# A two-block transformer tower: the first attention's units ordered by batch, with the second batch's norms, transposes and values placed between its first units

## What was changed

The units are ordered by batch first. Ahead of the loop only the 1024 tokens of batch 0 are normed, transposed and turned into values. The norms of batch 1 are made by VectorE in units 0 and 1 and by ScalarE in unit 2; its two groups of transposes and its eight blocks of values take ten further slots of the ring, two in each of units 3 to 7 (FILL). The square root of the norms is computed on VectorE by three Newton steps instead of on ScalarE, and the transposed norms are no longer scaled on the way out. Weights are loaded every 2 units, their low part is made on GpSimd, and the attention's bias is added in four pieces in units 12 to 18. The stores of the values go from ScalarE's queue to SyncE's, and the broadcast stores into QI and KI go into units 1 and 2. The core of the diff:

```diff
-        UNITS = [(b, p, odd) for p in range(PAIRS) for b in range(B) for odd in range(2)]
-        WG = 4
+        UNITS = [(b, p, odd) for b in range(B) for p in range(PAIRS) for odd in range(2)]
+        WG = 2
+        FILL = {}
+        for n, job in enumerate([("T", g) for g in range(2)] + [("V", t) for t in range(KB, TB)]):
+            FILL[3 + n // 2, 3 + n % 2 * 2] = job
...
                 if i == KB - 1 and u + 1 < NU:
                     RING1.append(("M", u + 1))
+                if (u, i) in FILL:
+                    RING1.append(FILL[u, i])
                 RING1.append(("C", u, i))
@@ SyncE
+            for t in range(4):
+                store_v(t)
             for u in range(2):
                 move_k(u)
                 move_q(u)
+            for t in range(4, KB):
+                store_v(t)
+            values_stored(0)
...
+                if v in (1, 2):
+                    dst, src = (QI, q2_of(0)[32:32 + D2]) if v == 1 else (KI, k2_of(0)[0:D2])
+                    sp.dma_start(...).then_inc(img_init, 16)
@@ GpSimd
+            def low_w(nth):
+                pool.wait_ge(wh_done, nth + 1)
+                nc.gpsimd.tensor_tensor(WL[:, :, :, :], WRAW[:, :, :, :], WH[:, :, :, :].bitcast(F32), ALU.subtract)\
+                    .then_inc(wl_done, 1)
...
+                    if i == 4 and (u + 3) % WG == 0 and u + 3 < NU:
+                        low_w((u + 3) // WG)
+                    if i == 5 and u in (12, 14, 16, 18):
+                        add_bias((u - 12) // 2)
@@ ScalarE, ahead of the loop
+            for g in range(2):
+                norm0(0, g, 2)
+            for g in range(2):
+                for c in range(2):
+                    x_high(0, g, c)
             high_w(0)
             for u in range(2):
                 for h in range(2):
                     high(u, h)
-            v_blocks(2)
-            v_blocks(3)
+            high_w(1)
+            for n in range(16):
+                copy_v(n)
@@ ScalarE, in the loop
+                    if (u, i) in FILL:
+                        kind, n = FILL[u, i]
+                        if kind == "T":
+                            for c in range(2):
+                                x_high(1, n, c)
+                        else:
+                            copy_v1(n)
...
+                    if (u, i) in ((2, 1), (2, 3)):
+                        norm0(1, i // 2, 4)
@@ VectorE
+            def ln_scale(j, b, g):
+                lo, hi = KB * b + 4 * g, KB * b + 4 * g + 4
+                sd, rs, nb = SD[:, j, lo:hi], RS[:, j, lo:hi], NB[:, j, lo:hi]
+                for t in range(lo, hi):
+                    note(nc.vector.bn_aggr(MV[:, j, t, :], STAT[:, j, t, :]))
+                dve.wait_ge(dve_step, cnt[0])
+                link(nc.vector.tensor_scalar(sd, MV[:, j, lo:hi, 1], LN[j][2], None, ALU.add))
+                link(nc.vector.tensor_scalar(rs.bitcast(I32), sd.bitcast(I32), 1, None, ALU.logical_shift_right))
+                link(nc.vector.tensor_scalar(rs.bitcast(I32), rs.bitcast(I32), -1, 0x5F3759DF, ALU.mult, ALU.add))
+                for _ in range(3):
+                    link(nc.vector.scalar_tensor_tensor(out=nb, in0=rs, scalar=-0.5, in1=rs, op0=ALU.mult, op1=ALU.mult))
+                    link(nc.vector.tensor_tensor(nb, nb, sd, ALU.mult))
+                    link(nc.vector.scalar_tensor_tensor(out=rs, in0=nb, scalar=1.5, in1=rs, op0=ALU.add, op1=ALU.mult))
...
             for u in range(NU):
                 for i in range(KB):
                     ...
-                    if i == 3 and (u + 3) % WG == 0 and u + 3 < NU:
-                        low_w((u + 3) // WG)
                     if i >= D_AT and u > 0:
                         recip(u - 1, i - D_AT)
+                    if (u, i) in ((0, 1), (0, 4)):
+                        ln_stats(0, 1, i // 4)
+                    if (u, i) in ((0, 3), (0, 5)):
+                        ln_scale(0, 1, i // 5)
+                    if (u, i) in ((0, 6), (0, 7)):
+                        token_norm(1, 0, i - 6)
+                    if (u, i) in ((1, 1), (1, 3)):
+                        token_norm(1, 1, i // 3)
+                    if (u, i) in ((1, 4), (1, 6)):
+                        ln_stats(1, 1, i // 6)
+                    if (u, i) in ((1, 5), (1, 7)):
+                        ln_scale(1, 1, i // 7)
+                    if (u, i) in FILL and FILL[u, i][0] == "T":
+                        for c in range(2):
+                            x_low0(1, FILL[u, i][1], c)
@@ TensorE
             for u in range(2):
                 for h in range(2):
                     a_job(u, h)
-            for n in range(16, 24):
+            for n in range(8):
                 v_tile(n)
             for i in range(KB):
-                v_tile(24 + i)
+                v_tile(8 + i)
                 b_job(i)
             m_job(0)
...
+                    if (u, i) in FILL:
+                        kind, n = FILL[u, i]
+                        for c in range(2):
+                            if kind == "T":
+                                transpose0(1, n, c)
+                            else:
+                                v_tile(2 * n + c)
                     c_job(u, i)
```

More of the change, by code:

```diff
@@ L56, in tower @@
         XC = sb("XC", [P, N], F32R)
+        with nc.sbuf_tensor("BIGR", [P, 12288], F32R) as BIGR:
+            pass
         BIG = sb("BIG", [P, 12288])
@@ L161, in tower @@
         VC = H * D1
[L162 to L166, removed]
+        WVR = BIG[:, 2048:2048 + 2 * VC]
+        WVH = [BIGR[:, 6144 + VC * i:6144 + VC * i + VC] for i in (0, 1)]
+        WVL = [BIGR[:, 6144 + VC * i:6144 + VC * i + VC] for i in (2, 3)]
+        VS = [[BIG[:, 3584 + VC * i:3584 + VC * i + VC] for i in range(3)],
+              [BIG[:, 9216 + VC * i:9216 + VC * i + VC] for i in range(2)]]
         WF1 = DRO[:, 0:2 * F]
@@ L211, in tower @@
         v_copied = sem("v_copied")
-        v_stored = [sem(f"v_stored{i}") for i in range(4)]
+        v_stored = [[sem(f"v_stored{b}{i}") for i in range(3 - b)] for b in range(B)]
+        ln_done = sem("ln_done")
+        rows_in = sem("rows_in")
+        n0_act = sem("n0_act")
+        n0_dve = sem("n0_dve")
+        tr0_done = sem("tr0_done")
+        xh0 = sem("xh0")
+        xl0 = sem("xl0")
+        bias_step = sem("bias_step")
         v1_in = [sem(f"v1_in{b}") for b in range(B)]
@@ L320, in tower, with t_bank @@
         AUX_NO = {key: k for k, key in enumerate(AUXJ)}
+        AUX_CNT = {key: k + 1 for k, key in enumerate(AUXJ)}
         def v_bank(n):
-            return PS[:, 4 + n % 3 if n < 16 else 2 + n % 2, 0:VC // 2]
+            t, half = n // 2, n % 2
+            return PS[:, 2 + half, 0:VC // 2] if t < KB else slot(RING1_NO["V", t])[:, half, 0:VC // 2]
+        def t_bank(b, g, c):
+            return PS[:, 2 * g + c, :] if b == 0 else slot(RING1_NO["T", g])[:, c, :]
         def aux_bank(key):
@@ L360, in _ @@
             sp.dma_start(WVR, a["wv"]).then_inc(wv_in, 16)
+            sp.dma_start(rows[:, :, :], a["rows"].partition_broadcast(P)).then_inc(rows_in, 16)
             for dst, src in [(identF[:, :], a["ident"]),
@@ L366, in _ @@
                              (WP2[:, 0, :, :].rearrange("p b c -> p (b c)"), a["wp2"]),
[L367 to L368 removed]
+                             (gw[:, :], a["gw"].partition_broadcast(P))]:
                 sp.dma_start(dst, src).then_inc(loads, 16)
@@ L386, in move_q, with store_v, values_stored @@
                 sp.dma_start(q2_of(u)[D1:P].bitcast(F32), q1_of(u)[0:D1].bitcast(F32)).then_inc(moved_q[u % 2], 16)
[L388 to L391, removed]
+            def store_v(t):
+                b = t // KB
+                i = t % KB % (3 - b)
+                sp.wait_ge(v_copied, 2 * t + 2 if t < KB else KB + t + 1)
+                sp.dma_start(VD[:, b, :, t % KB, :].rearrange("a p c -> p a c"), VS[b][i].rearrange("p (a c) -> p a c", a=PAIRS))\
+                    .then_inc(v_stored[b][i], 16)
+            def values_stored(b):
+                for i in range(3 - b):
+                    sp.wait_ge(v_stored[b][i], 16 * len(range(i, KB, 3 - b)))
+            sp.wait_ge(wh_done, 1)
+            sp.wait_ge(wl_done, 1)
+            sp.dma_start(WRAW[:, :, :, :].rearrange("p a b c -> p (a b c)"), a["w1"][UNITS[WG][1]]).then_inc(raw1, 16)
+            for t in range(4):
+                store_v(t)
             for u in range(2):
@@ L394, in _ @@
                 move_q(u)
-            for i in range(4):
-                sp.wait_ge(v_stored[i], 64)
+            for t in range(4, KB):
+                store_v(t)
+            values_stored(0)
             for g in range(2):
                 load_v(g)
+            sp.wait_ge(consts, 10)
             for v in range(NU):
[L400 to L407, removed]
+                if v == 10:
+                    values_stored(1)
                 if v % 2 == 0 and 2 <= v < NU - 2:
@@ L410, in _ @@
                     load_v(v // 2 + 1)
```

(143 more changed lines are left out.)

108 lines of the change are left out of this document (60 added, 48 removed).

## The computation

```python
h = tok_ref(x, mask)                       # one-hot conv + layer norm with gamma, beta
xn = layernorm(h)                          # eps 1e-5, no gain, no bias
qkv = xn @ qkv_w.T + qkv_b                 # 192 -> 3 * 768
scores = q @ k.T / 8;  attn = softmax(scores)   # per batch and head, 1024 x 1024
h = h + (attn @ v) @ proj_w.T + proj_b
h = h + second_block(layernorm(h))         # not touched
```

## Baseline

| What | Before |
|---|---|
| time, median of 3 runs (lowest to highest) | 1338.85 us (1333.7 to 1340.57) |
| the profiled execution: its time, its span | 1341.79 us, 1340.0 us |
| busy share of the span: PE, DVE, ACT, POOL | 84%, 65%, 48%, 35% |
| PE busy in 20-40, 40-60, 60-80, 80-100, 100-120 us | 3.83, 11.50, 10.76, 15.22, 13.87 us |
| granted clock of PE in those | 0.63, 0.60, 0.91, 0.83, 0.94 |
| 300-400 us, busy: PE, DVE, ACT, POOL | 94.48, 74.85, 47.64, 61.33 us; clock 1.00 |
| 740-780 us, busy: PE, DVE | 34.95, 21.88 us; clock 0.91 |
| DVE, one bn_stats of 128x192 / four of them | 357 ns / 1.13 us |
| DVE, one of the two steps of the token norm on four blocks | 1.41 us |

### Its profile

How to read it: one execution, slowest core, us unless ns; L and a number is a source line. 1 busy time by engine, 2 the same in 40 slices (tenths; PEclk the granted TensorE clock), 3 DMA queues, 4 the chain that set the end, 5 groups by cost and what they waited for, 6 DMA issues and landing times.

```text
span 1340.0 us, 14362 instructions
## 1 busy us (share of the span) xinstructions
PE 1126.7 (84%) x5388; PEld 609.3 (45%) x5388; DVE 875.4 (65%) x1318; ACT 648.0 (48%) x793; POOL 474.7 (35%) x224
## 2 busy tenths in 40 slices
PE   2568999999999999999999856877787777767998
PEld 2555544444444444444444644632222222225888
DVE  5655777777777687777775664578888887626000
ACT  2443545444544454445444133147777776754233
POOL 3122756665666566656667210040000000002400
PEclk8688999999999999999999978559999999997999
DMA  5943010111111101101110005701211211000000
GB/s 134 127 120 96 20 40 17 47 32 23 46 34 24 40 21 35 48 16 40 32 24 1 0 1 159 258 0 37 69 39 37 69 39 36 5 20 7 24 12 13
DMA packets 36097, 61.78 MB, mean 46 GB/s; under 512 B 8167, under 2 KB 22826, under 8 KB 35802
## 3 DMA queue, kind: packets, MB, share of 16 engines
q1 hardware_dynamic: 23484, 54.58, 15.3%
q10 hardware_dynamic: 12544, 6.29, 1.6%
HBM read 26.15 MB, written 20.45 MB: 35 GB/s over the span
## 4 chain that ended last, share of the span: by engine, by line
PE 59%; DVE 27%; ACT 5%; issue 5%; DMA 2%; SPq 1%; ACTq 0%; POOL 0%; DVEq 0%; POOLq 0%
PE PS L1216 9%; PE PS L1348 6%; DVE MC L887 6%; PE PS L1201 6%; PE PS L1167 6%; PE PS L1302 6%; DVE MC L987 5%; PE PS L1143 5%; PE PS L1202 4%; PE PS L1452 4%; DVE DRO L900 3%; PE PS L1415 3%; DVE MZ L891 2%; PE PS L1335 2%; PE PS L1265 2%
## 5 line engine op out<-in xcount | busy, mean ns | idle before, releaser
L540 POOL TENSOR_TENSOR PA<-PA 128x1024 f32<-128x1024 f32 x144 | 343.9, 2388 | 64.4 <-ACT PA L679 57.4
L887 DVE TENSOR_REDUCE MC<-PS 128x1 f32<-128x1024 f32 x192 | 234.0, 1219 | 123.8 <-PE PS L1167 122.1
L679 ACT ACTIVATE PA<-PS 128x1024 f32<-128x1024 f32 x192 | 195.6, 1026 | 220.5 <-PE PS L1202 219.9
L987 DVE TENSOR_REDUCE MC<-PS 128x1 f32<-128x512 f32 x384 | 247.1, 686 | 62.8 <-PE PS L1302 62.4
L732 ACT ACTIVATE PA<-PS 128x1024 f32<-128x1024 f32 x192 | 194.3, 1024 | 76.1 <-PE PS L1335 70.6
L1216 PE MATMUL PS<-PA,V 128*64 128x512 f32 x768 | 207.1, 617 | 17.6 <-ACT DRO L661 9.0
L1201 PE MATMUL PS<-QK 128*128 128x512 f32 x384 | 171.4, 446 | 0.0
L1302 PE MATMUL PS<-QK 64*128 64x512 f32 x384 | 105.6, 541 | 64.6 <-DVE MC L987 55.9
L1202 PE MATMUL PS<-QK 128*128 128x512 f32 x384 | 152.3, 397 | 0.0
L503 POOL COPY BIG<-BIG 128x256 f32<-128x256 f32 x12 | 4.8, 402 | 413.8 <-ACT BIG L613 413.8
L1201 PEld LDWEIGHTS PS<-QK 128*128 128x128 f32 x384 | 72.3, 188 | 144.2 <-issue 95.8
(11 more groups left out here) (158 smaller groups left out, 1385.4 us busy)
## 6 DMA issues: line engine op xcount, KB each, us to landing
QK<-QK SPq DMA_DIRECT2D x48, 256.0 KB, 2.8
VD<-BIG ACTq DMA_DIRECT2D x16, 384.0 KB, 3.1
V<-VD SPq DMA_DIRECT2D x12, 512.0 KB, 3.9
QK<-QI SPq DMA_DIRECT2D x12, 512.0 KB, 3.7
QK<-KI SPq DMA_DIRECT2D x12, 512.0 KB, 4.5
KI<-PA SPq DMA_DIRECT2D x12, 384.0 KB, 7.5
QI<-QK SPq DMA_DIRECT2D x6, 384.0 KB, 7.1
QI<-PA SPq DMA_DIRECT2D x6, 384.0 KB, 8.2
```

Source lines behind the costliest of these rows:

```text
L540: nc.gpsimd.tensor_tensor(psum_of(u), prob(g), psum_of(u), ALU.add).then_inc(psum_step, 1)
L679: nc.scalar.activation(prob(g).rearrange("p (x n) -> p x n", x=2), slot(k), ACT.Exp, scale=D1 ** -0.5)\
L887: nc.vector.tensor_reduce(MC[:, u % 2, i:i + 1], B1, AX.XY, ALU.max, negate=True).then_inc(rowmax, 1)
L987: nc.vector.tensor_reduce(MC2[:, n % 2, i, e, hh:hh + 1], PS[:, (2 * w + e) % 3, :], AX.X, ALU.max)\
```

## A guess before measuring

The first attention's exponentials were taken as TensorE-bound, the stretch ahead as a chain through VectorE, ScalarE, DMA and TensorE. Terms -36 + 17 + 5 + 6 - 5 = -13, taken as -18: 1321 us, 8 in 10 between 1303 and 1338.

## On the chip

Slower: a run takes 0.68% more time than it did.

The change makes the kernel slower: 1344.3 us (median of 10 runs, 1343.2 to 1349.64) against 1337.09 us (median of 10, 1332.77 to 1340.57); the ratio of the means (1345.8 and 1336.7 us) is 1.0068, 95% interval 1.0047 to 1.0089. The profiled execution took 1348.59 us with a span of 1346.7 us, against 1341.79 and 1340.0 us before. It is one of the longer ones: six of the ten runs lie at 1343 to 1345 us, four at 1347 to 1350 us. The profiled execution before is a long one too, 4.7 us above its median, so the two profiles differ by 6.7 us of span, close to the 7.2 us between the medians.

A forecast was written before the change was run, and what follows sets the result against it.

The forecast's parts named there:

- The stretch ahead of the loop: Before the first exponential: only two token groups prepared, projections start near 42 us, first exponential near 85 us; 36 us gained.
- The transposes and values on TensorE: In the loop: TensorE receives 80 value matmuls at 0.185 us and 16 transposes, 17 us together.
- bubbles in the ring of score tiles: In the loop: ten more ring slots cost 5 us of bubbles.
- VectorE's norms in units 0 and 1: Some 20 us of norms where VectorE has about a quarter free; bursts ahead of row maxima cost 6 us.
- the free quarter of VectorE's time: In units 0 and 1: VectorE has about a quarter of its time free for some 20 us of norms.
- Weights' low parts moved from VectorE to GpSimd: In the loop: low weights, 2.24 us each, leave VectorE and fewer row maxima come late; 5 us back.
- The step from the sum, -13 us, to -18 us: Whole kernel: terms sum to -13 us; -18 us taken as bubbles may hide in waits already there.
- The way to the slower side: Filled steps stop the ring, 3 us each for ten; VectorE 15 us behind in units 0 to 3; 1365 us.
- a stall of that place: Before unit 0's first projections: a 6.63 us VectorE stall on the way in the kernel before.

## Review

### Why the prediction was wrong

The prediction was a gain of 18 us, to 1321 us, and "faster" with 0.79. Measured was a loss of 7.2 us by the medians. In the two profiles the first exponential of the attention loop comes 33.1 us earlier, the loop takes 40.7 us longer, and the rest of the kernel 0.8 us less. The main cause of the slowdown is VectorE's norms of the second batch in the first two of the 24 units of the loop (units 0 and 1): they cost 22.2 us where 6 us were forecast, 17.5 us of it because they ran beside GpSimd's adds. Of the prediction's terms:

- **The stretch ahead of the loop, forecast 36 us shorter: right.** The first exponential came at 88.1 us instead of 121.2 us, 33 us. The projections began at 43.9 us (forecast 42), and with the four value stores ahead of the first move of K it took 5.3 us longer from there to the first row-maximum matmuls, 20.6 against 15.3 us (forecast 6).
- **The transposes and values on TensorE, forecast at 17 us, and bubbles in the ring of score tiles, 5 us: near in sum, by luck.** Measured were 9.6 us in the unit with the transposes and 11.4 us in the four with the values, 21 against 22 us. The split was not as thought. The eight value slots had no bubbles: TensorE idles 1.1 us in each of those four units, as before, and the three of the four units with nothing else changed rose by 3.1 to 3.3 us for 20 of them. The two groups of transposes cost 1.6 us, and 8.0 us of waiting with the clock that went with it: VectorE emptied their slot behind a row maximum, a split of the maxima and a reciprocal. With the slot emptied first, that unit took 28.0 instead of 36.0 us, and the kernel 1339.2 us.
- **VectorE's norms in units 0 and 1, forecast at 6 us: the step that failed, and the main cause of the measured slowdown.** They cost 22.2 us: with the norms left out, the two units took 48.3 us instead of 70.5 us and the kernel, in one execution, 1322.95 us. I had counted the free quarter of VectorE's time and the instructions at the durations of the stretch ahead of the loop. But in the loop GpSimd adds probabilities, 2.38 us each, for 61% of the time before and 49% in these two units after, and an instruction of the token norm's first step, or one of several of the scale's small steps, that begins inside an add ends only as the add ends or up to 0.2 us later. TensorE then waits for the row maximum behind it, 16.3 us in all, and its clock falls. With six of the seven adds of each unit cut to 8 columns and the norms left where they are, the two units took 52.1 us; over the whole loop 17.5 of the 22.2 us are the norms beside the adds, and 4.7 us are left for the norms' volume and the adds that stayed in full. The chain of dependent instructions on four elements meets the adds with very short work: 2.37 us instead of 0.17 us. With the norms put back ahead of the loop, where GpSimd is idle, the four stretched groups of instructions cost 6.1 us instead of 20.6 us and the kernel took 1337.85 us.
- **Weights' low parts moved from VectorE to GpSimd, forecast to give 5 us back: right by itself, and taken back by a term that the sum lacks.** Units 9, 13 and 17, which held them, fell by 1.4 us each (27.7 to 26.3 us), and unit 5, which now also holds value blocks, rose by 1.8 us where its neighbours rose by 3.1 to 3.3 us: 5.7 us in all. But the attention's bias, now added on GpSimd in units 12, 14, 16 and 18 at 1.80 us a piece, lengthened these four by 1.2 to 1.3 us each, 5.0 us in all. In each of them the small instruction that makes the second part of the split maxima (8 elements per partition) took 1.73 us instead of 0.20 us beside the bias piece, and TensorE waited 1.3 us for it (in no other unit of the loop more than 0.3 us). It is the same effect as in units 0 and 1, read from the trace; no run took the bias pieces alone away.
- **The step from the sum, -13 us, to -18 us**, taken because bubbles might hide in waits, was not worked out from anything, and the measured units leave no such 5 us.
- **The way to the slower side** was named with VectorE falling 15 us behind in units 0 to 3 and 3 us for each filled slot, 1365 us. The first half came about, with 22 us. The second did not: only the two slots of transposes waited.

The sign was in the profile before: there the weights' low part took 2.24 us on average in the loop for 256 elements, and 0.42 us ahead of it, and the first split of the maxima had a median of 1.81 us and a minimum of 0.19 us, for 8 elements. One step of the chain ahead of the loop, VectorE's 6.63 us for 96 elements, stood beside GpSimd's 6.77 us bias add. I read it as a stall of that place that would go, and not as a price that such instructions pay beside GpSimd wherever they stand. The Trainium skill, page "SBUF — State Buffer", section "Who interferes with whom", states the rule: VectorE and GpSimd share a pair of SBUF ports as an exclusive lock, for which a VectorE instruction with two SBUF inputs contends with a GpSimd instruction that reads SBUF. The trace agrees, with 2.32 us for 0.16 us of such an instruction on four elements. The same section says that a reduce never contends on this chip; the trace does not speak against it: the 192 row maxima took 1.16 to 1.23 us throughout, but they read PSUM, and no reduce of this loop reads SBUF. TensorE's lower clock has a share in the cost: for the same matmuls of units 0 and 1 TensorE was busy for 54.2 us with the norms there and for 47.4 us without them, so 6.9 of the 22.2 us are slower matmuls and 15.4 us are waits.

With both repairs, norms ahead of the loop and the transposes' slot emptied first, the kernel takes 1330.88 us, 0.4% less than the kernel before the change (interval 0.2 to 0.5%). That is about 5 us, where 18 us had been forecast.

### What to carry to other kernels

Before filling an engine's idle share with small work, look at what its neighbour does at that time: beside a GpSimd that is busy for half of the time or more, price a VectorE instruction of the kinds that were held up here (a tensor with a tensor, both in SBUF, or a scalar step from SBUF to SBUF) by what may be left of the neighbour's instruction and not by its own length alone. The ratio of maximum or median to minimum of a small instruction in the trace before tells it. And where a piece of work takes a slot of a ring, put what empties the slot first in its engine's queue in that step; here the wait was otherwise paid twice, once in time and once in TensorE's clock.

### What the runs showed of the hardware

- A VectorE instruction on 4 elements per partition took 0.17 us alone and up to 2.37 us beside a GpSimd add of 2.37 us that had started 0.03 us earlier. A token-norm instruction of 192 elements took 0.41 us and up to 2.55 us.
- The order of the starts decides: in units 0 and 1 of the change the small instructions that began 0.06 to 0.16 us before an add kept their 0.16 to 0.20 us, and the token-norm instructions that began 0.08 and 0.16 us before one kept their 0.41 us.
- Not held up inside an add: aggregates of the statistics (0.15 us), statistics (0.34 us beside a GpSimd instruction of 1.27 us), and instructions that read PSUM, such as the projections' 0.76 us and the reciprocal's 0.95 us.
- The reverse is hardly to be seen: GpSimd's adds kept 2.38 us on average before and after. The two that began while a token-norm instruction ran took 2.50 and 2.56 us.
- TensorE's granted clock fell to a mean of 0.83 in a 20 us window in which it was busy for 15.5 us and waited once for 4.5 us, and stayed at 1.00 in the same unit without this wait.
